# Moving the product with V one unit later, and another form of the feed-forward norm, in a windowed-attention stack

### What does this kernel compute?

```python
x = layernorm(x + causal_attention(x))
for i in range(6):
    # shift_tokens, qkv (128 -> 3*1024), l2norm of q and k, scales, rotary;
    # each query block of 32 sees its own 32 keys and the 32 before; softmax; @ v; @ Wo
    x = attn_layer(shift_tokens(x), Wqkv[i], q_scale[i], k_scale[i], Wo[i]) + x
    # mu, var over the 128 channels; xn = (x-mu)/sqrt(var+1e-5)*g + b
    # a, gate = split(xn @ W1 + b1); (a * gelu(gate)) @ W2 + b2
    x = ffn_layer(shift_tokens(x), ln_g[i], ln_b[i], W1[i], b1[i], W2[i], b2[i]) + x
x = layernorm(x_first + x)
```

### Which lines change?

The transposes of the probabilities (now into bank KB, where those of k also go), their copy and the product with V are done one step later, for unit n-3, the product right behind the scores of unit n-2. The transposes of the results follow those of q and k. The orders on ScalarE and VectorE are changed to match; the special order for the unit with the Gelus (`late`) goes. In the feed-forward norm one matmul with `center` (identity minus the mean matrix) gives the deviation in PSUM; ScalarE squares it from there and multiplies it by the gain; the reciprocal root is broadcast by four transposes instead of a VectorE diagonal and a matmul with ones.

TensorE:

```diff
             def step(n):
...
+                if 0 <= m3 < N:
+                    pe.wait_ge(exp_done, m3 + 1)
+                    pe.wait_ge(kt_copied, 2 * min(m2 + 1, N))
+                    for h in range(HP):
+                        last = turn(KB[:, h * P:(h + 1) * P], pr[:, 2 * h:2 * h + 2, :].rearrange("p h d -> p (h d)"))
+                    last.then_inc(pt_done, 1)
                 if n < N:
...
                     need(pe, qt_copied, n - 1)
-                    need(pe, pt_copied, n - 2)
...
                     last.then_inc(proj_done, 1)
+                ff(n, 3)
                 if 0 <= m2 < N:
...
                     last.then_inc(s_done, 1)
-                ff(n, 3)
                 if 0 <= m3 < N:
-                    pe.wait_ge(o_done, m3 + 1)
...
-                    last.then_inc(ot_done, 1)
+                    pe.wait_ge(pt_copied, m3 + 1)
+                    pe.wait_ge(vwin_in[m3 % 2], landed(m3))
+                    need(pe, ot_copied, m3)
...
+                    last.then_inc(pv_done, 1)
                 if n < N:
...
                                      start=True, stop=True).then_inc(v_done, 1)
                 ff(n, 0)
-                pe.wait_ge(raw_done, min(n + 1, N))
-                pe.wait_ge(sq_done, min(n + 1, N))
-                if 0 <= m2 < N and not late:
-                    turn_probabilities(m2)
                 if 0 <= m < N:
                     pe.wait_ge(norm_done, m + 1)
-                    need(pe, kt_copied, 2 * m)
+                    need(pe, pt_copied, m3 + 1)
...
                     last.then_inc(kt_done, 1)
+                    pe.wait_ge(raw_done, min(n + 1, N))
+                    pe.wait_ge(sq_done, min(n + 1, N))
...
                     last.then_inc(qt_done, 1)
+                if 0 <= m3 < N:
+                    pe.wait_ge(o_done, m3 + 1)
...
+                    last.then_inc(ot_done, 1)
                 ff(n, 1)
-                if 0 <= m2 < N and late:
-                    turn_probabilities(m2)
-                if 0 <= m2 < N:
-                    pe.wait_ge(pt_copied, m2 + 1)
...
-                    last.then_inc(pv_done, 1)
                 ff(n, 2)
...
-                        nc.tensor.matmul(F1, mean_w[:], stream[:, batch(bb, PAD, T)], start=True, stop=True).then_inc(mean_done, 1)
+                        pe.wait_ge(center_ready, 1)
+                        nc.tensor.matmul(F1, center[:], stream[:, batch(bb, PAD, T)], start=True, stop=True).then_inc(dev_done, 1)
...
-                        pe.wait_ge(dg_done, f + 1)
-                        nc.tensor.matmul(F1, ones[:], fdg[:].rearrange("p t c -> p (t c)"), start=True, stop=True).then_inc(bc_done, 1)
+                        pe.wait_ge(frs_done, f + 1)
+                        for t in range(NT):
+                            last = turn(FB[:, t * P:(t + 1) * P], frs[:, t:t + 1].broadcast_to([P, P]))
+                        last.then_inc(bc_done, 1)
```

ScalarE, the norm, and its order of a step before and after (piece and unit; `ff` are the feed-forward pieces):

```diff
-                        nc.scalar.activation(fsq[:], fd[:], ACT.Square).then_inc(fsq_done, 1)
+                        need(act, var_done, f)
+                        nc.scalar.activation(fsq[:], F1, ACT.Square).then_inc(fsq_done, 1)
+                        need(act, xn_done, f)
+                        nc.scalar.activation(fd[:], F1, ACT.Identity, scale=lng[:, f // B:f // B + 1]).then_inc(fdg_done, 1)
```

VectorE, the norm, and its order:

```diff
-                        nc.vector.tensor_tensor(fd[:], stream[:, batch(bb, PAD, T)], F1, ALU.subtract).then_inc(dev_done, 1)
...
-                        nc.vector.tensor_tensor(fdg[:], ident[:].unsqueeze(1).broadcast_to([P, NT, P]),
-                                                frs[:].unsqueeze(2).broadcast_to([P, NT, P]), ALU.mult).then_inc(dg_done, 1)
...
-                        nc.vector.scalar_tensor_tensor(out=fxn[:], in0=fd[:], scalar=lng[:, l:l + 1], in1=F1,
-                                                       op0=ALU.mult, op1=ALU.mult).then_inc(xn_done, 1)
+                        nc.vector.tensor_tensor(fxn[:], fd[:], FB, ALU.mult).then_inc(xn_done, 1)
```

More of the change, by code:

```diff
@@ L145, in build @@
         mean_w = sb("mean_w", [P, P])
+        center = sb("center", [P, P])
         neghalf = sb("neghalf", [P, H])
@@ L207, in build @@
         frs = sb("frs", [P, NT])
-        fdg = sb("fdg", [P, NT, P])
         fxn = sb("fxn", [P, T])
@@ L251, in build @@
         y_half, y_added, bias_done, be_done = sem("y_half"), sem("y_added"), sem("bias_done"), sem("be_done")
-        mean_done, dev_done, fsq_done, var_done, fv_done, frs_done, dg_done, bc_done, xn_done = (
-            sem("mean_done"), sem("dev_done"), sem("fsq_done"), sem("var_done"), sem("fv_done"), sem("frs_done"),
-            sem("dg_done"), sem("bc_done"), sem("xn_done"))
+        center_ready, dev_done, fsq_done, var_done, fv_done, frs_done, fdg_done, bc_done, xn_done = (
+            sem("center_ready"), sem("dev_done"), sem("fsq_done"), sem("var_done"), sem("fv_done"), sem("frs_done"),
+            sem("fdg_done"), sem("bc_done"), sem("xn_done"))
         gate_done, gelu_done, up_done, h_done, down_done, ff_added = (
@@ L395, in step @@
                         pool.wait_ge(fv_done, f + 1)
-                        need(pool, dg_done, f)
+                        need(pool, bc_done, f)
                         pool.tensor_tensor(frs[:], fv[:], neghalf[:, 0:NT], ALU.pow).then_inc(frs_done, 1)
@@ L419, in _ @@
             make_table(0)
+            pool.tensor_tensor(center[:], ident[:], mean_w[:], ALU.subtract).then_inc(center_ready, 1)
             pool.wait_ge(stream_in, 2 * B)
@@ L517, in step @@
                 m, m2, m3 = n - 1, n - 2, n - 3
-                late = u == 7 and n >= 2 * UNITS - 1
+                if 0 <= m3 < N:
+                    act.wait_ge(pt_done, m3 + 1)
+                    need(act, pv_done, m3)
+                    nc.scalar.activation(pT[:].rearrange("p h t -> p (h t)"), KB, ACT.Copy).then_inc(pt_copied, 1)
                 if n < N:
@@ L535, in step @@
                     nc.scalar.activation(pr[:], sm[:], ACT.Exp).then_inc(exp_done, 1)
[L536 to L542, removed]
-                if 0 <= m2 < N and not late:
-                    probabilities(m2)
+                if 0 < m < N:
+                    act.wait_ge(sub_done, m)
+                    first = 0 if m % NT else 2 * WIN
+                    nc.scalar.activation(SB_.rearrange("p (h k) -> p h k", k=2 * WIN),
+                                         masks[:, first:first + 2 * WIN].unsqueeze(1).broadcast_to([P, HH, 2 * WIN]),
+                                         ACT.Copy).then_inc(mask_done, 1)
+                if n < N:
+                    act.wait_ge(v_done, n + 1)
+                    need(act, pv_done, n - 2)
+                    nc.scalar.activation(vn[:, n % 3].rearrange("p r h d -> p (r h d)"), VB, ACT.Copy).then_inc(v_copied, 1)
                 if 0 <= m < N:
@@ L553, in step @@
                                              KB[rows, :].rearrange("p (h t) -> p h t", t=P), ACT.Copy).then_inc(kt_copied, 1)
+                ff(n, 1)
+                if 0 <= m3 < N:
+                    it3, hf3, j3 = m3 // UNITS, m3 % UNITS // NT, m3 % NT
+                    act.wait_ge(ot_done, m3 + 1)
+                    need(act, y_half, 2 * it3 - 1 + hf3)
+                    nc.scalar.activation(oT[:, hf3 * HP:(hf3 + 1) * HP, j3 * P:(j3 + 1) * P],
+                                         OB.rearrange("p (h t) -> p h t", t=P), ACT.Copy).then_inc(ot_copied, 1)
+                if 0 <= m < N:
                     act.wait_ge(qt_done, m + 1)
                     nc.scalar.activation(qT[:].rearrange("p h t -> p (h t)"), QK[:, 1, :], ACT.Copy).then_inc(qt_copied, 1)
-                if 0 <= m2 < N and late:
[L557 to L565, removed]
-                ff(n, 2)
[L567 to L576, removed]
+                ff(n, 2)
             def gelu(f, c, bank):
@@ L738, in _ @@
             dve.wait_ge(params_in, 16 * DEPTH * (3 + 2 * NF))
[L740 to L745, removed]
             def step(n):
                 l, b, it, u, hf, j = unit_of(n)
-                m2 = n - 2
-                late = u == 7 and n >= 2 * UNITS - 1
+                m2, m3 = n - 2, n - 3
                 ff(n, 0)
@@ L766, in step @@
                     nc.vector.tensor_reduce(ss[:], sq, AX.X, ALU.add).then_inc(red_done, 1)
-                if 0 <= m2 < N and not late:
-                    sums(m2)
+                if 0 <= m3 < N:
+                    dve.wait_ge(pv_done, m3 + 1)
+                    dve.wait_ge(rl_done, m3 + 1)
+                    need(dve, ot_done, m3)
+                    nc.vector.tensor_tensor(on[:], OB.rearrange("p (h d) -> p h d", d=D),
+                                            rl[:].unsqueeze(2).broadcast_to([P, HH, D]), ALU.mult).then_inc(o_done, 1)
                 ff(n, 1)
@@ L779, in step @@
                                             ALU.mult).then_inc(cos_done, 1)
-                if 0 <= m2 < N and late:
-                    sums(m2)
-                if n < N:
```

(42 more changed lines are left out.)

### What did one profiled run look like?

One profiled execution on the slowest core, in us unless ns is written; L12 is line 12 of the kernel. 1 busy time (PEld: TensorE's weight loads), 2 busy tenths in 40 slices (PEclk: granted clock), 3 DMA queues, 4 the chain that ended last, 5 costly groups with the idle time before them and its releaser, 6 DMA issues.

```text
span 4367.7 us, 104611 instructions
## 1 busy us (share of the span) xinstructions
PE 3983.9 (91%) x38924; PEld 2262.2 (52%) x38924; DVE 3544.8 (81%) x4816; ACT 2926.6 (67%) x4793; POOL 2276.2 (52%) x1241
## 2 busy tenths in 40 slices
PE   6888769999999999999999999999999999999995
PEld 3444435555555555555555555555555555555553
DVE  5666668888888888888888888888888888888885
ACT  3445457777767777777777767777676777777773
POOL 1000056556556656565665665665565665556562
PEclk9999989999999999999999999999999999999997
DMA  2000012222222222222222222222222222222221
GB/s 61 6 2 5 0 35 57 53 55 55 68 63 54 56 54 55 74 57 56 55 53 62 68 58 53 56 54 70 64 55 54 55 54 74 56 55 55 54 54 36
DMA packets 282819, 224.92 MB, mean 51 GB/s; under 512 B 68342, under 2 KB 275828, under 8 KB 282356
## 3 DMA queue, kind: packets, MB, share of 16 engines
q1 hardware_dynamic: 282356, 218.70, 19.8%
HBM read 21.33 MB, written 2.10 MB: 5 GB/s over the span
## 4 chain that ended last, share of the span: by engine, by line
PE 62%; issue 20%; ACT 13%; DVE 2%; POOL 1%; SPq 1%; DMA 0%; ACTq 0%; POOLq 0%; DVEq 0%
PE banks L1081 14%; PE banks L902 13%; PE banks L1096 8%; PE banks L1160 8%; PE banks L1139 6%; PE banks L1111 5%; PE banks L1166 3%; ACT fg L583 2%; ACT kT L552 2%; ACT qT L555 1%; ACT L535 1%; ACT L583 1%; PE banks L1209 1%; PE banks L1213 1%; ACT pr L535 1%
## 5 line engine op out<-in xcount | busy, mean ns | idle before, releaser
L404 POOL TENSOR_TENSOR heads_qk<-heads_qk,tab 128x1024 f32<-128x1024 f32 x384 | 904.4, 2355 | 1222.0 <-ACT heads_qk L524 1221.9
L415 POOL TENSOR_TENSOR rn<-cl,neghalf 128x16 f32<-128x16 f32 x384 | 1177.1, 3065 | 32.0 <-POOL cl L412 0.2
L524 ACT ACTIVATE heads_qk<-banks 128x1024 f32<-128x1024 f32 x384 | 393.7, 1025 | 725.5 <-PE banks L1081 721.2
L1081 PE MATMUL banks<-wqkv,stream 128*128 128x512 f32 x1536 | 762.9, 620 | 8.0 <-ACT qT L555 6.2
L755 DVE TENSOR_REDUCE mx<-banks 128x8 f32<-128x512 f32 x384 | 265.0, 690 | 428.5 <-PE banks L1096 428.5
L1139 PE MATMUL banks<-qv,pT 128*32 128x128 f32 x6144 | 412.5, 276 | 91.8 <-ACT pT L576 91.8
L766 DVE TENSOR_REDUCE ss<-heads_qk 128x16 f32<-128x1024 f32 x384 | 464.5, 1210 | 33.6 <-ACT heads_qk L527 33.6
L803 DVE TENSOR_TENSOR qkr<-heads_qk,rn 128x1024 f32<-128x1024 f32 x384 | 477.8, 1244 | 5.6 <-POOL rn L415 5.6
L1096 PEld LDWEIGHTS banks<-kT,qT 128*32 128x32 f32 x12288 | 322.0, 112 | 307.8 <-issue 306.1
L786 DVE TENSOR_TENSOR heads_qk<-heads_qk 128x1024 f32<-128x1024 f32 x384 | 468.5, 1220 | 13.8 <-POOL heads_qk L404 2.3
L775 DVE TENSOR_TENSOR heads_qk<-heads_qk,tab 128x1024 f32<-128x1024 f32 x384 | 466.6, 1215 | 0.5 <-issue 0.5
(11 more groups left out here) (135 smaller groups left out, 6845.3 us busy)
## 6 DMA issues: line engine op xcount, KB each, us to landing
p_vwin<-vn SPq DMA_DIRECT2D x1536, 64.0 KB, 2.1
qv<-vn SPq DMA_DIRECT2D x768, 64.0 KB, 2.1
qv<-vn SPq DMA_DIRECT2D x1344, 32.0 KB, 1.9
wqkv<-in_L_ffn_Wqkv_dram SPq DMA_DIRECT2D x12, 768.0 KB, 5.1
wo<-in_L_ffn_Wo_dram SPq DMA_DIRECT2D x6, 512.0 KB, 4.3
xin<-in_L_attn_x_dram SPq DMA_DIRECT2D x8, 256.0 KB, 2.8
w<-in_L_ffn_W_dram SPq DMA_DIRECT2D x6, 341.0 KB, 3.6
out_dram<-y SPq DMA_DIRECT2D x4, 256.0 KB, 2.3
```

Source lines behind the costliest of these rows:

```text
L404: pool.tensor_tensor(qs_.rearrange("p (a h) d -> p a h d", a=2), raw.rearrange("p (a h) d -> p a h d", a=2), tab[:, l % 2, 2 * j + 1, :].r ...
L415: pool.tensor_tensor(rn[:], cl[:], neghalf[:], ALU.pow).then_inc(rn_done, 1)
L1081: last = nc.tensor.matmul(QK[:, i, :], stream[:, batch(b, at, P)], wqkv[:, i * INNER + hf * 512:i * INNER + hf * 512 + 512], start=True, s ...
```

### How long did it take before?

| | before |
|---|---|
| median of three runs | 4376.83 us (4370.53 to 4377.12) |
| the profiled execution | 4369.52 us, span 4367.7 us |
| TensorE (PE) busy | 3983.9 us, 91% |
| VectorE (DVE) busy | 3544.8 us, 81% |
| ScalarE (ACT) busy | 2926.6 us, 67% |
| GpSimd (POOL) busy | 2276.2 us, 52% |
| from 700 to 4340 us: PE, DVE, ACT busy | 3433.88, 3085.52, 2581.14 of 3640 us |
| mean granted TensorE clock | 0.975 of full speed |

### What happened to the run time?

The edit saved 2.4% of the run time.

| | before | after |
|---|---|---|
| median | 4376.98 us | 4271.15 us (4266.59 to 4277.7) |
| ratio | | 0.9757, 95% interval 0.9733 to 0.9781 |
| span of the profiled execution | 4367.7 us | 4264.8 us |

A forecast was written before the change was run, and what follows sets the result against it. The tensor engine was taken to bound the windowed stage, busy in nearly all of it. Gains of 40 and 58 us minus a loss of 30 gave about 68 us less: 4310 us, range 4210 to 4410.

The forecast's parts named there:

- sign: Whole kernel: faster 0.70, within 0.2% 0.08, slower 0.22.
- the wait for the exponentials: TensorE's wait before the transposes of the probabilities, 40.4 us in all, should go; counted as 40 us gained.
- one more ScalarE pass in the norm: Gain multiplication before the q copy may lengthen the wait for the squares by a 0.62 us pass; 30 us lost.
- a better order on TensorE: Product with V directly after the scores: one switch less per unit, about 0.15 us, 58 us over 384 units.
- the unit with the Gelus: Its wait for the copied probabilities, about 1.95 us per iteration, moves behind the k copy and stays near 2 us.
- The rival named in the prediction: Projection waits 0.4 us for ScalarE's result and q copies in each of 384 units: 150 us more, 4460 us; slower 0.22.
- the VectorE passes taken away: VectorE passes that go with the change lie off the path; no gain was counted for them.

### Why was the prediction right in sign and range, and too small in size?

The prediction was faster, 4310 us with 4210 to 4410; measured were 4271 us. It expected 67 us less and 106 came. Its sum counted 40 us for the wait for the exponentials, minus 30 for one more ScalarE pass in the norm, plus 58 for a better order on TensorE. The sign and the larger term were right; that the time fell in the range is partly luck, since terms were off both ways: the order and the unit with the Gelus gave more than was counted, the norm cost less, and about 90 us of new recorded waits for the q and result copies and the scaled results stood in no term.

**Main cause.** The scores and the product with V, each a block of 32 small-tile matmuls (weights of 128x32), became neighbours, so TensorE changes between small tiles and full-size matmuls twice per unit instead of four times. (An iteration's eight units are numbered 0 to 7.) With the V projection put between them, and everything else of the change kept, the kernel took 4347.5 us instead of 4271.2: 76 of the 106 us. The trace says where: the product then takes 1.01 instead of 0.87 us and the pair of matmuls behind it 1.06 instead of 0.86, 0.30 to 0.34 us in six of the eight units of each of the 48 iterations, or about 0.33 x 6 x 48 = 95 us; fewer stretches with a lowered clock in that run (24 against 33) give part of it back. Some 17 of the 76 us (an estimate) belong to that run's own order, in which a full-size pair and not four transposes stands behind the scores, so the order is worth 59 to 76 us. The Trainium skill, "TensorEngine Tiling (Array Packing)", section "Key Properties", says that changing the tiling mode, not just the tile, drains the engine; the trace agrees in that the groups at a change are longer, and adds the price here, 0.33 us for a block set apart; the draining itself is not visible in it.

**The order term was mis-sized.** The prediction named this mechanism as the larger gain, but at 0.15 us in all 384 units, 58 us. In unit 1 the traces before and after show about 0.27 us. The 0.15 lies between the two excesses that it had read, 0.20 us on a pair behind the product and 0.08 us on four transposes behind the scores. The second was too small, because its yardstick, a third of twelve transposes (0.50 us), contained a hidden wait for the exponentials; four transposes take 0.44 us after the change. And it left out that the tile block itself becomes shorter (0.14 us). Nor did it see that two units of eight get nothing from the order: unit 7, with the Gelus and two table loads on ScalarE, where TensorE waits for the q and k copies, and unit 5, where it waits for the scaled results and the q copy; there TensorE has slack.

**The unit with the Gelus.** It was said that its wait of 1.95 us would move behind the k copy and stay near 2 us. It moved there, but became shorter: the longest wait for the k copy is 0.5 us in the windowed stage, and the unit takes 10.60 instead of 11.31 us, 34 us over 48 iterations. That step was wrong. The wait for the exponentials did go, as said; it was larger than the 40.4 us that the profile recorded, since in units 0 to 4 the transposes of the probabilities began 0.14 us after the exponential and 0.15 us later than the pair before them needed, about 36 us more (an estimate) that counted as busy time.

**What was given back.** Unit 2 waits for the result copy, unit 6 for the q copy, unit 4 for both the squares and the q copy; they gain nothing or lose up to 0.15 us, though the better order is worth 0.33 us in each. So the waits that went are for the larger part paid back: the kernel with the V projection between, in which they are gone as well, gained only 27 us (ratio 0.9938, 0.9912 to 0.9963), and about 13 of those stand at the layer changes told below. The rival named in the prediction, ScalarE's queue holding every projection back by 0.4 us, exists in part: 60.4 us of waits for the q copy, 140 times and not 384, at the ends of units 5, 6 and 7.

**The norm.** The loss from the gain pass ahead of the q copy was put at 30 us; the wait for the squares did not grow (49.1 to 48.9 us), and the loss is 0.22 us in unit 4, 11 us, and the cheaper broadcast does not make unit 5 shorter (8.47 against 8.40 us with the old norm), since the unit then ends with a wait for the q copy. With the old norm in the new order the kernel took 4271.4 us, the same as the change (4271.2). That the VectorE passes taken away (61 us of busy time) lie off the path was right.

**The clock, which the prediction left out.** Unit 5 took some 1.2 to 1.7 us longer in 33 of 48 iterations after the change, and in 15 before it, with another 7 such units 0, behind the wait of 1.95 us in unit 7. The 11 more cost the change about 15 us (an estimate at 1.4 us each). In one such unit of 9.90 us the granted clock was 0.85 of full speed, so part of it ran at the lower level, 1.2 GHz; it fell behind a wait of 1.05 us for the squares in unit 4. With one unused matmul put into that wait no unit was long any more, and the kernel took 4222.9 us, 48 us less than the change. So where the clock falls, the wait costs more behind it (1.2 to 1.7 us) than in it (1.05 us). The Trainium skill, "TensorE: Matmul & The Clock Gate", section "HAM oscillation — how this bites in real kernels", tells of waits between bursts after which the next matmuls run at half rate; the traces agree on that, but the waits of its example are several microseconds long, and 1.05 us came before the fall here. Why the same wait brought the clock down in 33 iterations of one kernel and in 15 of the other stays open.

**The rest.** Five times, where a layer changes, unit 2 was 2.7 to 4.8 us over its usual length before and 0.7 to 1.1 us after, 13 us together: the bias matmuls waited 8.4 us in all for the feed-forward weights, now 0.2 us. That this comes from V's copy standing earlier in ScalarE's order, so that the queue which issues the loads moves on sooner, is only argued.

### What carries over to other kernels?

When TensorE is busy nine tenths of the time, look inside the busy stretches: compare the same group of matmuls behind different neighbours, and put all small-tile work of a step side by side; delaying one of two dependent products by a pipeline step is a way to make them neighbours without waiting for the softmax between them, though other copies may then end last, as here in units 2, 4 and 6. Try the order without the delay only with the queue of the engine that feeds it in view: here it cost 3%. If the granted clock falls behind a short wait of TensorE, filling that wait with a matmul that nobody needs can pay; here it gave 48 us.

### What was not expected of the hardware?

Behind a wait of about 1.05 us, in an engine that is busy 92% of its time, the granted clock fell to its lower level in two thirds of the iterations; the added 0.86 us matmul left 0.2 us of it, and the clock stayed at 1.00 in both units. Directly around that wait stand only transposes and eight matmuls of one column, so it is not shown that a wait of this length alone would do it between full-size matmuls. And a tile block's price is on both sides of it: 0.14 us on the block and 0.20 us on the full-size pair behind it.
